# An attention and feed-forward kernel on one core: maximum beside score on TensorE, and three places for the probabilities

### What is the reference?

```python
def attn(x):                                  # x: (4, 1024, 128), H = 16, d = 8
    qkv = x @ W_qkv + b_qkv
    q, k, v = jnp.split(qkv, 3, axis=2)       # each reshaped to (B, N, H, d)
    energy = jnp.einsum('bqhe,bkhe->bqhk', q, k)
    attn = jax.nn.softmax(energy, axis=-1) / sqrt(E)
    out = jnp.einsum('bihv,bvhd->bihd', attn, v).reshape(B, N, E)
    return out @ W_out + b_out
x = x + layernorm(attn(layernorm(x)))
x = x + layernorm(ffn(layernorm(x)))          # butterfly, gelu, butterfly
```

### What does the change do?

The two sides of a maximum are no longer issued next to each other: each half step issues maximum side 1 and score side 0, then maximum side 0 and score side 1, then a half of the product with v. Each score waits for its own bank alone. The product with v lags one half step more, and the probabilities have three places for it in place of two. The copy of a unit's sums moves from the first step of the next unit to its second. At the start, ScalarE's copy into dn_y stands ahead of its copies of kx's constant rows, and the loads of unit 1 are issued only after those of unit 0 have landed.

```diff
--- before.py
+++ after.py
@@ -161,7 +161,7 @@
         qx = sb("qx", [P, NG, 2, QH], FP32R)
         kx = sb("kx", [P, NG, 2, N], FP32R)
         vst = sb("vst", [P, 2, KT, NG, HG, VW])
-        pr = sb("pr", [P, 4, 2, QH])
+        pr = sb("pr", [P, 6, 2, QH])
         mx = sb("mx", [P, 2, 2, 2 * QT, 2])
         negm = sb("negm", [P, 32])
         mt = sb("mt", [P, 32])
@@ -391,6 +391,8 @@
             store_k(0)
             sp.wait_ge(k_stored, KST)
             load_k(0, 0)
+            sp.wait_ge(k_loaded[0], LOAD)
+            sp.wait_ge(q_loaded[0], LOAD)
             load_unit(1)
             load_unit(2)
             load_unit(3)
@@ -653,6 +655,8 @@
                 act.wait_ge(part2_ready if n == 1 else part1_ready, parts_of(1))
                 act.dma_start(q_dram[0, 0, :, :, n].rearrange("g s e j t -> (e j) (g s) t"),
                               qkp[:, 0, n % 2, 0:QH].bitcast(FP32)).then_inc(q_stored[0], 16)
+            act.wait_ge(setup_mm, 2)
+            nc.scalar.copy(dn_y[:, 1, :], ps[:, 4, :]).then_inc(setup_copied, 1)
             act.wait_ge(q_stored[0], QST)
             for side in range(2):
                 for rep in range(PARTS):
@@ -666,8 +670,6 @@
                 nc.scalar.copy(kx[rows, 1:NG, :, :].rearrange("p g j t -> p g (j t)"),
                                kx[rows, 0:1, :, :].rearrange("p g j t -> p g (j t)").bitcast(FP32)
                                .to_broadcast([ROWS - PROD, NG - 1, 2 * N])).then_inc(ones_copied, 1)
-            act.wait_ge(setup_mm, 2)
-            nc.scalar.copy(dn_y[:, 1, :], ps[:, 4, :]).then_inc(setup_copied, 1)
 
             def read_piece(n):
                 (kind, half), b = PIECES_OF_BATCH[n % NPIECES], n // NPIECES + 1
@@ -706,11 +708,11 @@
             for s in range(TOTAL):
                 for n in range(HG):
                     act.wait_ge(exp_scores, HG * s + n + 1)
-                    if n == 0 and s > 1:
-                        act.wait_ge(pv_done, s - 1)
-                    nc.scalar.activation(pr[:, 2 * (s % 2) + n // 2, n % 2, :],
+                    if n == 0 and s > 2:
+                        act.wait_ge(pv_done, s - 2)
+                    nc.scalar.activation(pr[:, 2 * (s % 3) + n // 2, n % 2, :],
                                          ps[:, SCORE_BANKS[scores.place("s", s, n)], :], ACT.Exp).then_inc(exp_done, 1)
-                    if n == 1 and s % STEPS == 0 and s > 0:
+                    if n == 1 and s % STEPS == 1 and s > 1:
                         copy_o(s // STEPS - 1)
                 if piece_at(s + LEAD) is not None:
                     read_piece(piece_at(s + LEAD))
@@ -1032,43 +1034,42 @@
                     by, count = before
                     pe.wait_ge({"max": max_read, "exp": exp_done, "piece": piece_read}[by], count)
 
-            def max_pair(c, k):
+            def max_side(c, k, side):
                 u, r = c // STEPS, c % STEPS
                 g, j, t = u % NG, r // QT, r % QT
-                if c == STEPS and k == 0:
-                    pe.wait_ge(ones_copied, 2)
-                    pe.wait_ge(zeros_ready, 4)
-                if r == 0 and k == 0:
-                    pe.wait_ge(q_loaded[g], LOAD * (u // NG + 1))
-                    if u // NG % 2 == 0:
-                        pe.wait_ge(k_loaded[g], LOAD * (u // (2 * NG) + 1))
-                place_read(maxima.before("max", c, k))
+                if side == 1:
+                    if c == STEPS and k == 0:
+                        pe.wait_ge(ones_copied, 2)
+                        pe.wait_ge(zeros_ready, 4)
+                    if r == 0 and k == 0:
+                        pe.wait_ge(q_loaded[g], LOAD * (u // NG + 1))
+                        if u // NG % 2 == 0:
+                            pe.wait_ge(k_loaded[g], LOAD * (u // (2 * NG) + 1))
+                    place_read(maxima.before("max", c, k))
                 banks = ps[:, MAX_BANKS[maxima.place("max", c, k)], :]
-                for side in range(2):
-                    nc.tensor.matmul(banks[:, side, :], side_rows(qx, SROWS, side)[:, g, j, t * P:(t + 1) * P],
-                                     side_rows(kx, SROWS, side)[:, g, j, k * 512:(k + 1) * 512],
-                                     start=True, stop=True).then_inc(max_scores, 1)
-
-            def score_pair(s, j):
+                nc.tensor.matmul(banks[:, side, :], side_rows(qx, SROWS, side)[:, g, j, t * P:(t + 1) * P],
+                                 side_rows(kx, SROWS, side)[:, g, j, k * 512:(k + 1) * 512],
+                                 start=True, stop=True).then_inc(max_scores, 1)
+
+            def score(s, n):
                 u, kt = s // STEPS, s % STEPS
-                g = u % NG
-                if kt == 0 and j == 0:
+                g, j, side = u % NG, n // 2, n % 2
+                if kt == 0 and n == 0:
                     pe.wait_ge(m_loaded[u % 2], MLOAD * (u // 2 + 1))
-                for side in range(2):
-                    place_read(scores.before("s", s, 2 * j + side))
-                for side in range(2):
-                    nc.tensor.matmul(ps[:, SCORE_BANKS[scores.place("s", s, 2 * j + side)], :],
-                                     side_rows(kx, ROWS, side)[:, g, j, kt * P:(kt + 1) * P],
-                                     side_rows(qx, ROWS, side)[:, g, j, :],
-                                     start=True, stop=True).then_inc(exp_scores, 1)
+                place_read(scores.before("s", s, n))
+                nc.tensor.matmul(ps[:, SCORE_BANKS[scores.place("s", s, n)], :],
+                                 side_rows(kx, ROWS, side)[:, g, j, kt * P:(kt + 1) * P],
+                                 side_rows(qx, ROWS, side)[:, g, j, :],
+                                 start=True, stop=True).then_inc(exp_scores, 1)
 
             def weigh_v(s, part):
+
                 u, kt = s // STEPS, s % STEPS
                 b, g = u // (2 * NG), u % NG
-                if kt == 0 and part == 1:
+                if s < 0 or (kt == 0 and part == 0):
                     return
                 t = slice(0, QH) if kt == 0 else slice(part * QH // 2, (part + 1) * QH // 2)
-                if part == 0:
+                if part == 0 or kt == 0:
                     pe.wait_ge(exp_done, HG * (s + 1))
                 if kt == 0:
                     pe.wait_ge(o_bank_free, u + 1)
@@ -1076,9 +1077,9 @@
                         pe.wait_ge(piece_split, splits_before(piece_of("v", b, 1) + 1))
                 for h in range(HG):
                     last = nc.tensor.matmul(ps[32 * h:32 * h + VW, 5, t], vst[:, b % 2, kt, g, h, :],
-                                            pr[:, 2 * (s % 2) + h // 2, h % 2, t],
+                                            pr[:, 2 * (s % 3) + h // 2, h % 2, t],
                                             start=(kt == 0), stop=(kt == STEPS - 1 and part == 1))
-                if kt == 0 or part == 1:
+                if part == 1:
                     last.then_inc(pv_done, 1)
 
             def make_piece(n):
@@ -1160,27 +1161,27 @@
                     project_out(n // 3 - 1)
 
             for c in range(LEAD):
-                max_pair(c, 0)
-                max_pair(c, 1)
+                for k in range(2):
+                    for side in (1, 0):
+                        max_side(c, k, side)
                 if piece_at(c) is not None:
                     make_piece(piece_at(c))
             for s in range(TOTAL):
-                if s + LEAD < TOTAL:
-                    max_pair(s + LEAD, 0)
-                score_pair(s, 0)
-                if s > 0:
-                    weigh_v(s - 1, 0)
-                if s + LEAD < TOTAL:
-                    max_pair(s + LEAD, 1)
-                score_pair(s, 1)
-                if s > 0:
-                    weigh_v(s - 1, 1)
+                for j in range(2):
+                    if s + LEAD < TOTAL:
+                        max_side(s + LEAD, j, 1)
+                    score(s, 2 * j)
+                    if s + LEAD < TOTAL:
+                        max_side(s + LEAD, j, 0)
+                    score(s, 2 * j + 1)
+                    weigh_v(s - 2 + j, 1 - j)
                 if s == TOTAL - 1:
                     project_out(2)
                     transpose_x1(0)
                 if piece_at(s + LEAD) is not None:
                     make_piece(piece_at(s + LEAD))
                 beside_attention(s - (TOTAL - 11))
+            weigh_v(TOTAL - 2, 1)
             weigh_v(TOTAL - 1, 0)
             weigh_v(TOTAL - 1, 1)
 
```

### What does the profiler show before the change?

The page is one execution under the profiler, slowest core; times in us unless marked ns, Lnnn a source line. Parts: engine busy times, 40 slices in busy tenths (PEclk is TensorE's granted clock), DMA queues, the critical chain, the costliest instruction groups (busy, mean ns, idle before and its releaser), DMA issues.

```text
span 864.2 us, 17436 instructions
## 1 busy us (share of the span) xinstructions
PE 771.4 (89%) x6564; PEld 344.6 (40%) x6564; DVE 709.0 (82%) x954; ACT 655.2 (76%) x1201; POOL 259.7 (30%) x327
## 2 busy tenths in 40 slices
PE   4178999999999999999999999999999999899995
PEld 2033333333333343333333433333333333346874
DVE  6487899999998878999998789999999999456672
ACT  2504888888888878888888888888888888777674
POOL 5512433633333458443301210000000000023664
PEclk9557999999999999999999999999999999999999
DMA  7921111163231102453300002422200001010101
GB/s 195 157 61 35 37 43 44 43 189 67 44 67 44 44 20 91 138 138 86 52 23 15 13 13 69 115 44 43 44 19 19 20 19 34 8 39 31 46 25 49
DMA packets 35540, 49.33 MB, mean 57 GB/s; under 512 B 13955, under 2 KB 23428, under 8 KB 34438
## 3 DMA queue, kind: packets, MB, share of 16 engines
q1 hardware_dynamic: 31074, 37.07, 18.4%
q0 software_dynamic: 2592, 9.44, 3.3%
q10 hardware_dynamic: 1796, 1.76, 0.8%
HBM read 32.25 MB, written 15.99 MB: 56 GB/s over the span
## 4 chain that ended last, share of the span: by engine, by line
PE 83%; ACT 8%; issue 4%; DVE 4%; POOL 1%; DMA 1%; ACTq 0%; POOLq 0%; DVEq 0%
PE ps L1078 32%; PE ps L1048 22%; PE ps L1060 18%; ACT pr L711 5%; PE ps L1203 3%; PE ps L1197 2%; DVE mx L840 2%; PE ps L1099 2%; ACT kx L666 1%; PE ps L1004 1%; PE ps L1140 1%; PE ps L1009 1%; DMA q_parts<-qkp 1%; PE ps L1127 1%; POOL rs L593 0%
## 5 line engine op out<-in xcount | busy, mean ns | idle before, releaser
L840 DVE TENSOR_REDUCE mx<-ps 128x2 f32<-128x1024 f32 x512 | 622.3, 1224 | 91.2 <-PE ps L1048 80.9
L711 ACT ACTIVATE pr<-ps 128x512 f32<-128x512 f32 x1024 | 556.5, 595 | 95.3 <-PE ps L1060 94.5
L1078 PE MATMUL ps<-pr,vst 128*9 128x256 f32 (+1 forms) x3840 | 311.6, 396 | 0.0
L1048 PE MATMUL ps<-kx,qx 62*128 62x512 f32 x1024 | 259.2, 505 | 28.1 <-ACT dn_y L670 19.0
L1060 PE MATMUL ps<-qx,kx 64*128 64x512 f32 x1024 | 225.2, 424 | 44.8 <-ACT pr L711 44.7
L1048 PEld LDWEIGHTS ps<-kx,qx 62*128 62x128 f32 x1024 | 98.0, 189 | 253.9 <-issue 206.0
L1060 PEld LDWEIGHTS ps<-qx,kx 64*128 64x128 f32 x1024 | 109.2, 184 | 95.0 <-ACT pr L711 73.8
L551 POOL CAST mparts<-mt 128x32 fp32r<-128x32 f32 x32 | 6.7, 211 | 415.9 <-DVE mt L855 415.9
L1078 PEld LDWEIGHTS ps<-pr,vst 128*9 128x9 f32 x3840 | 57.0, 88 | 118.5 <-issue 62.3
L692 ACT COPY osb<-ps 128x512 f32<-128x512 f32 x32 | 18.8, 586 | 24.4 <-PE ps L1078 24.4
L1203 PE MATMUL ps<-wdn,wst 128*128 128x128 f32 x256 | 32.6, 278 | 0.8 <-ACT wst L729 0.8
(11 more groups left out here) (102 smaller groups left out, 393.9 us busy)
## 6 DMA issues: line engine op xcount, KB each, us to landing
kx<-k_parts SPq DMA_DIRECT2D x64, 128.0 KB, 4.3
qx<-q_parts SPq DMA_DIRECT2D x124, 64.0 KB, 3.1
q_parts<-qkp SPq DMA_DIRECT2D x21, 256.0 KB, 5.4
wst<-L_ffn_up_weights POOLq DMA_DIRECT2D x9, 512.0 KB, 4.3
wst<-L_ffn_down_weights POOLq DMA_DIRECT2D x9, 512.0 KB, 4.1
k_parts<-qkp SPq DMA_DIRECT2D x8, 512.0 KB, 4.9
o_sums<-osb SPq DMA_DIRECT2D x128, 18.0 KB
o_in<-o_sums SPq DMA_DIRECT2D x16, 144.0 KB
```

Source lines behind the costliest of these rows:

```text
L711: nc.scalar.activation(pr[:, 2 * (s % 2) + n // 2, n % 2, :], ps[:, SCORE_BANKS[scores.place("s", s, n)], :], ACT.Exp).then_inc(exp_done, 1)
L840: nc.vector.tensor_reduce(mx[:, c // STEPS % 2, :, c % STEPS, k], ps[:, MAX_BANKS[maxima.place("max", c, k)], :], AX.X, ALU.max).then_inc( ...
L1048: nc.tensor.matmul(banks[:, side, :], side_rows(qx, SROWS, side)[:, g, j, t * P:(t + 1) * P], side_rows(kx, SROWS, side)[:, g, j, k * 512: ...
L1078: last = nc.tensor.matmul(ps[32 * h:32 * h + VW, 5, t], vst[:, b % 2, kt, g, h, :], pr[:, 2 * (s % 2) + h // 2, h % 2, t], start=(kt == 0) ...
```

### What were the times without the change?

| | before |
|---|---|
| median of the runs | 866.66 us |
| the profiled execution's own time | 866.02 us |
| its span | 864.2 us |
| TensorE (PE) busy | 771.4 us, 89% |
| VectorE (DVE) busy | 709.0 us, 82% |
| ScalarE (ACT) busy | 655.2 us, 76% |
| reduction of a maximum (DVE), mean, 512 of them | 1224 ns |
| exponential (ACT), mean, 1024 of them | 595 ns |

### What was predicted before the run?

Attention was taken as bound by TensorE's own 1.25 us per half step, unchanged. From 866.7 us, 38 for unit ends and 7 for the start came off and 0.6 was added: 822 us, range 788 to 850.

### Faster or slower?

Faster: a run takes 5.8% less time than it did.

The kernel after took 816.41 us (median of four runs, 815.03 to 817.85) against 866.82 us before on the same chip: a ratio of 0.9419, 95% interval 0.9397 to 0.944, so 5.8% or 50.4 us less. The profiled execution took 815.72 us with a span of 813.8 us.

A forecast was written before the change was run, and what follows sets the result against it.

The forecast's parts named there:

- the stall at the end of each unit: End of each attention unit: ScalarE's 0.77 us idle plus 0.59 us copy, 1.36 us in 31 units; 38 of 42 us go.
- the slack that should take up nearly all of the copy: Behind each unit's end: the looser exponential loop's slack takes up most of the 0.59 us copy.
- The half step: Attention's repeated step: stays at about 1.25 us; alternatively, with TensorE slack, 0.05 us less each, 26 us more, 796 us.
- two loops of about 1.25 us: Attention half step: TensorE's own run stays; the equally long wait of both scores for one exponential is loosened.
- a stagger of 0.1 us between the two sides: Sides ordered 1, 0, 0, 1: losing it in 512 half steps costs 51 us, giving 873; a part, about 845.
- The start: First maximum, with dn_y copied ahead, waits for its loads alone, near 30 us: 8 us earlier, 7 counted.
- the extra half product at the end: End of the kernel: an extra half product costs 0.6 us.

### Why was the prediction right, and which of its terms were not?

The time was forecast at 822 us with a range of 788 to 850, and came out at 816.4, 50.4 us less than before. The main cause is as forecast: the stall at the end of each unit of attention is mostly gone, which gave about 33 of the 50.4 us. A shorter half step gave 15, which was not forecast, the start 7 to 8, and one late load took 5 to 6 back. Four points:

1. **The end of a unit: right, 38 us forecast, about 33 measured.** Before, ScalarE idled 0.77 us for the last product with v, then copied the unit's sums for 0.59 us, and TensorE's scores waited behind it; a unit took 21.46 us where its 16 half steps of 1.249 us make 19.98, an excess of 1.48 us. After, the copy has no idle time in front of it and the excess is 19.91 - 16 x 1.218 = 0.42 us. That is 1.06 us in each of 31 units, 33 us. The step that was mis-sized is the slack that should take up nearly all of the copy: part of the 0.59 us is still there, as 0.33 us of waiting in front of a score. Of the 33 us some 23 were there in a kernel with the later product with v, the third place, the late copy and the new start, but with maxima and scores in pairs and both scores waiting together (837.8 us, a unit of 20.57 us with half steps of 1.24); about 3 more came with each score waiting for its own bank, and 6 with the first score issued ahead of the maximum's second half. The later product with v and the third place were not tried each by itself. The late copy does not work without them: moved alone, in the kernel before, it gave 924.9 us, since the next unit's first product with v then stood 1.71 us behind that very copy.

2. **The half step was put down as unchanged: wrong, it fell from 1.249 to 1.218 us, about 15 us.** The prediction saw two loops of about 1.25 us, TensorE's own run and the wait of both scores of a pair for one exponential, and took the first for a floor. It was the second that set the pace. Before, the weights of a pair of scores began to load 0.11 us behind the end of the older pair's first exponential, to within a nanosecond or two in nine of ten half steps, and 0.23 to 0.25 us after the maximum. Near the end, where no maxima are left and TensorE has less to do, the exponentials of the kernel before still came in pairs 1.25 us apart (its timeline):

```profile
746.32 1.09 ACT L711 ACTIVATE pr<-ps 128x512 f32<-128x512 f32 x2 [0.16 <-PE ps L1060]
747.57 1.09 ACT L711 ACTIVATE pr<-ps 128x512 f32<-128x512 f32 x2 [0.16 <-PE ps L1060]
```

So the 0.37 us from score to v, which the forecast counted as TensorE's own, held a part of that wait. In the kernel with pairs just named, with each score waiting for its own bank and nothing else changed, the weights were loaded 0.11 us after the maximum and v came 0.34 us after the scores. That edit alone took 837.8 to 822.0 us, through the half step and through a shorter stall behind the copy. TensorE's own run is 1.218 us, and it bounds the kernel after: groups 0.34 us and 0.33 us apart, then 0.55 us for v. VectorE's reduction, recorded as 1.222 us long, could pass for the limit. It is not: it begins 0.43 us after the maximum's second half whether VectorE was idle before or not, and an operation behind it can begin 1.14 us after its start. The Trainium skill, "TensorE: Matmul & The Clock Gate", Part 3, says of tiled matmuls that they start and end in strict order. From group to group the rows of the kernel after agree. Inside the second group they do not: the score, which is issued fourth, is recorded 1 to 10 ns ahead of the maximum, which is issued third, in 402 of 431 completely recorded half steps between 100 and 700 us. Nothing in this account rests on those few nanoseconds.

3. **The maximum beside the score is worth little by itself.** With sides paired as before but each score waiting alone, the kernel took 822.0 us, 5.6 us more than after, with the same half step of 1.218 us. The difference sits at the ends of units, 20.11 against 19.91 us, where the early score waits no longer. What the prediction named as the strongest way to a slower kernel, a stagger of 0.1 us between the two sides that the order of sides 1, 0, 0, 1 would lose, did not show: with the sides alternating the kernel took 815.0 us, not to be told from 816.4, and the groups were still 0.34 us apart.

4. **The start: right, 7 us forecast, 7.5 measured** by putting the start alone back (823.9 us; 6.4 by the ratios to the kernel before on each chip); the first score came 7.7 us earlier in the trace. The forecast's reason holds: the first maximum no longer waited for ScalarE's copies, but for the load of q, until 30.68 us in place of 38.35. The 0.6 us for the extra half product at the end was not measured by itself.

What the prediction did not see took 6.1 us back. In the third last unit, the store and load of the next unit's rows of maxima stood in SyncE's queue behind two loads of attention sums. In both kernels the load could be issued only about 15 us after these loads were (14.7 before, 15.4 after). Before, the first score that needed it came 18.4 us after them, and so in time; with shorter units it was due after some 14. TensorE waited 2.79 us and then ran at the granted clock of 0.50 until about 690 us. With the two exchanged in the queue the kernel took 810.3 us. So the nearness of forecast and result owes something to luck, to errors of opposite sign: 15 us too little for the half step, and 5 + 6 us too much for the unit's end and the queue.

### What carries over to other kernels?

When two loops have the same length, an engine's own time can't be read from the distance of its instructions: part of it may be the other loop's wait, so look at when the weights are loaded, not only at when matmuls start, and at a stretch in which one of the two loops has less to do. Wait for each buffer right before the instruction that writes it, not for two ahead of a pair; in this kernel that was 15.8 us. The copy that frees a bank could be moved only together with the product that waits for it (alone it cost 57 us). When the units of a pipeline get shorter, transfers that landed just in time have to be looked at again.

### What did the hardware show that was not expected?

- Short pauses of TensorE can cost more than themselves. With pauses of 1.71 us once per unit, the granted clock fell in some units: it was granted at 0.89 from 192 to 194 us, at 0.50 (1.2 GHz) from 194 to 196, and at 1.00 again from 198. Before the fall TensorE had paused from about 191.7 to 193.42 us. Behind another pause of the same length, which ended at 171.29 us, it stayed at 1.00. It fell behind about half of the pauses; what decided which is not shown. 57 us were lost where the pauses alone account for 21.
- The second pair of 62- and 64-row matmuls of 512 columns starts 0.34 us after the first, whichever side comes first in it, at the full granted clock.
- A reduction of 128x1024 is recorded as 1.22 us long on VectorE, but an operation behind it can start 1.14 us after it did. Equal lengths of a record and of a loop do not show that this engine is the limit.
- A small store took 9.7 us from its issue to the load that waited for it when it stood behind two loads of sums in the queue, and 2.5 us ahead of them.
